# Masked maxima of short query tiles gathered in one PSUM bank, with the mask added by TensorE, and a new dealing of the pieces

## What was changed

Masked pieces of the query tiles that are 128 or 256 keys wide are taken for four or two groups together, side by side in one bank; TensorE adds the triangular mask to them with one more matmul (identity times `tri`), and VectorE reduces the bank with one plain reduction to four or two columns. Wider masked pieces stay as they were. Plain pieces of a tile now stand ahead of its masked ones. A round has 38 pieces, 11 of them for the first half, and they are dealt to the steps by two lists. Before round 0 the 11 pieces run in one go, with the normalization behind them. In the experts, the wait for the first batch's output transfer moves from the clearing of ACC to the first product of the second batch. `ident` and `tri` become float32r tiles, read as float32 where they were before.

```diff
-ITEMS = 48
+ITEMS = 38
+EARLY = 11
+
+FIRST = (7, 7, 7, 6, 4, 4, 3, 6, 6, 5, 5, 5)
+SHARE = (4, 3, 2, 2, 4, 4, 4, 4, 4, 3, 2, 2)
...
     for t in range(NT):
-        for g in range(NG):
-            if t >= 4:
-                every.append((t, g, 0, 0, CH))
-            every.append((t, g, 1, CH * (t // 4), (t % 4 + 1) * 128))
+        if t >= 4:
+            every += [(t, g, 1, 0, 0, CH) for g in range(NG)]
+        w = (t % 4 + 1) * 128
+        n = max(1, CH // w // 2 * 2)
+        every += [(t, g, n, 1, CH * (t // 4), w) for g in range(0, NG, n)]
...
     if J == 0:
-        return pieces(0, 16 + 8 * step, 24 + 8 * step) if step < 4 else pieces(1, 6 * step - 24, 6 * step - 18)
-    return pieces(J + 1, 4 * step, 4 * step + 4) if J + 1 < HEADS else []
+        own = sum(FIRST[:4])
+        first = sum(FIRST[:step])
+        return pieces(0, EARLY + first, EARLY + first + FIRST[step]) if step < 4 else pieces(1, first - own, first - own + FIRST[step])
+    first = sum(SHARE[:step])
+    return pieces(J + 1, first, first + SHARE[step]) if J + 1 < HEADS else []
...
             def reduce_pieces(some):
...
-                    src = MX[:, n % 2, 0:w]
-                    if masked:
-                        ins = dve.tensor_tensor_reduce(out=junk[:, n % 2, 0:w], in0=src, in1=tri[:, CH - w:CH], scale=1.0,
-                                                       scalar=-3.0e38, op0=ALU.add, op1=ALU.max, accum_out=M2[:, t, g, 0:1])
+                    k = 0 if masked else 1
+                    src = MX[:, n % 2, 0:groups * w]
+                    if masked and groups == 1:
+                        ins = dve.tensor_tensor_reduce(out=junk[:, n % 2, 0:w], in0=src, in1=tri[:, CH - w:CH].bitcast(F32),
+                                                       scale=1.0, scalar=-3.0e38, op0=ALU.add, op1=ALU.max,
+                                                       accum_out=M2[:, t, g, 0:1])
                     else:
-                        ins = dve.tensor_reduce(M2[:, t, g, 1:2], src, AX_X, ALU.max)
+                        ins = dve.tensor_reduce(M2[:, t, g:g + groups, k], src.rearrange("p (g q) -> p g q", g=groups),
+                                                AX_X, ALU.max)
...
             for b in range(B):
                 dve.wait_ge(s["wf"], b + 1)
-                if b:
-                    dve.wait_ge(s["out"], 16 * NC * b)
                 link(dve.memset(ACC[:, :, :], 0.0))
...
+                    if b and e == 0:
+                        dve.wait_ge(s["out"], 16 * NC)
                     tt(TA[:, 4 * c:4 * c + 4, :], tiles(MX[:, c, :]),
...
             def max_pieces(some):
...
-                    mm(MX[:, n % 2, 0:w], QTA[:, t * 128:(t + 1) * 128], KT[J // HPG][g][:, k0:k0 + w],
-                       start=True, stop=True).then_inc(s["m2"], 1)
+                    o = MX[:, n % 2, 0:groups * w].rearrange("p (g q) -> p g q", g=groups)
+                    for k in range(groups):
+                        ins = mm(o[:, k, :], QTA[:, t * 128:(t + 1) * 128], KT[J // HPG][g + k][:, k0:k0 + w],
+                                 start=k == 0, stop=groups == 1)
+                    if groups > 1:
+                        ins = mm(o[:, :, w - 128:w], identR[:, :], bc(tri[:, CH - 128:CH], groups), start=False, stop=True)
+                    ins.then_inc(s["m2"], 1)
...
-                        half = len(some) // 2
-                        max_pieces(some[half * hh:half * hh + half])
+                        half = (len(some) + 1) // 2
+                        max_pieces(some[half:] if hh else some[:half])
```

More of the change, by code:

```diff
@@ L134, in build @@
         XP = ps("XP", [128, CH])
-        ident = sb("ident", [128, 128])
-        tri = sb("tri", [128, CH])
+        identR = sb("ident", [128, 128], F32R)
+        ident = identR[:, :].bitcast(F32)
+        tri = sb("tri", [128, CH], F32R)
         wk2 = sb("wk2", [128, 128])
@@ L310, in _ @@
             link = ch.link
-            pool.memset(ident[:, :], 0.0).then_inc(s["idn"], 1)
-            pool.memset(tri[:, :], 0.0).then_inc(s["idn"], 1)
+            pool.memset(ident, 0.0).then_inc(s["idn"], 1)
+            pool.memset(tri[:, :].bitcast(F32), 0.0).then_inc(s["idn"], 1)
             pool.wait_ge(s["idn"], 2)
-            pool.affine_select(out=ident[:, :], in_=ident[:, :], compare_op=ALU.not_equal, fill=1.0, base=0,
+            pool.affine_select(out=identR[:, :], in_=identR[:, :], compare_op=ALU.not_equal, fill=1.0, base=0,
                                pattern=[[-1, 128]], channel_multiplier=1).then_inc(s["idn"], 1)
@@ L904, in reduce_pieces @@
             def reduce_pieces(some):
-                for n, t, g, masked, k0, w in some:
+                for n, t, g, groups, masked, k0, w in some:
                     dve.wait_ge(s["m2"], n + 1)
@@ L918, in stack_max @@
                 own = half_of(c)
-                dve.wait_ge(s["m2red"], J * ITEMS + (48 if c else 16))
+                dve.wait_ge(s["m2red"], J * ITEMS + (ITEMS if c else EARLY))
                 dve.wait_ge(s["ta"], 2 * J + c + 1)
@@ L1004, in _ @@
             keys_turned(0, 1, MX[:, 1, :])
-            reduce_pieces(pieces(0, 0, 8))
+            reduce_pieces(pieces(0, 0, EARLY))
             newton_begin(last)
@@ L1008, in _ @@
             normalize(last)
-            reduce_pieces(pieces(0, 8, 16))
             stack_max(0, 0)
@@ L1150, in turn_rows @@
                 for t in range(HALF):
-                    ins = pe.transpose(o[:, t * 128:t * 128 + 128], src[:, t, :], ident[:, :])
+                    ins = pe.transpose(o[:, t * 128:t * 128 + 128], src[:, t, :], ident)
                 return ins
@@ L1257, in max_turn @@
                 pe.wait_ge(s["comb"], T + 1)
-                pe.transpose(XP[0:MAXES, 0:128], MB[:, :], ident[:, :]).then_inc(s["mt"], 1)
+                pe.transpose(XP[0:MAXES, 0:128], MB[:, :], ident).then_inc(s["mt"], 1)
             def scores(U, kt):
@@ L1301, in turn_stack @@
                     t = c * HALF + i
-                    ins = pe.transpose(o[:, i * 128:i * 128 + 128], x[:, t, :, :].rearrange("p g r -> p (g r)"), ident[:, :])
+                    ins = pe.transpose(o[:, i * 128:i * 128 + 128], x[:, t, :, :].rearrange("p g r -> p (g r)"), ident)
                 return ins
@@ L1316, in max_pieces @@
             def max_pieces(some):
-                for n, t, g, masked, k0, w in some:
+                for n, t, g, groups, masked, k0, w in some:
                     J, i = n // ITEMS, n % ITEMS
-                    if i in (0, 16):
-                        pe.wait_ge(s["qta"], 2 * J + i // 16 + 1)
+                    if i in (0, EARLY):
+                        c = 1 if i else 0
+                        pe.wait_ge(s["qta"], 2 * J + c + 1)
                         if J % HPG == 0:
-                            pe.wait_ge(s["kTa"], 2 * (J // HPG) + i // 16 + 1)
-                            pe.wait_ge(s["kTd"], 2 * (J // HPG) + i // 16 + 1)
+                            pe.wait_ge(s["kTa"], 2 * (J // HPG) + c + 1)
+                            pe.wait_ge(s["kTd"], 2 * (J // HPG) + c + 1)
                     if n >= 2:
                         pe.wait_ge(s["m2red"], n - 1)
-                    mm(MX[:, n % 2, 0:w], QTA[:, t * 128:(t + 1) * 128], KT[J // HPG][g][:, k0:k0 + w],
-                       start=True, stop=True).then_inc(s["m2"], 1)
+                    o = MX[:, n % 2, 0:groups * w].rearrange("p (g q) -> p g q", g=groups)
[5 more added lines that the diff above has]
+                    ins.then_inc(s["m2"], 1)
             for c in range(NC):
@@ L1409, in _ @@
             pe.wait_ge(s["kTd"], 2)
-            max_pieces(pieces(0, 0, 8))
-            max_pieces(pieces(0, 8, 16))
+            pe.wait_ge(s["tri"], 1)
+            max_pieces(pieces(0, 0, EARLY))
             pe.wait_ge(s["norm"], UNITS)
             out_part(3, 0)
-            pe.wait_ge(s["m2red"], 16)
+            pe.wait_ge(s["m2red"], EARLY)
             turn_q(0, 1, MX[:, 1, :])
@@ L1504, in turn_out @@
                 for t in range(4):
-                    ins = pe.transpose(XP[:, t * 128:(t + 1) * 128], OV[:, t * 128:(t + 1) * 128], ident[:, :])
+                    ins = pe.transpose(XP[:, t * 128:(t + 1) * 128], OV[:, t * 128:(t + 1) * 128], ident)
                 ins.then_inc(s["ovt"], 1)
```

## What the kernel has to compute

```python
scores = jnp.einsum('bqhd,bkhd->bhqk', q, k) * scale
causal = jnp.tril(jnp.ones((S, S), dtype=bool))
scores = jnp.where(causal[None, None], scores, jnp.finfo(scores.dtype).min)
probs = jax.nn.softmax(scores, axis=-1)
attn = jnp.einsum('bhqk,bkhd->bqhd', probs, v).reshape(B, S, NH * HD)
x = x + jnp.einsum('bso,ho->bsh', attn, wo)
...
for e in range(E):
    g = jax.nn.silu(h @ w1.T) * (h @ w3.T)
    out = out + jnp.einsum('tf,hf->th', g, w2[e]) * wfull[:, e:e + 1]
```

## Where the time went without the edit

| | |
|---|---|
| median of 3 runs | 1287.48 us (1284.69 to 1287.69) |
| profiled execution | 1292.02 us, span 1290.3 us |
| busy | PE 1194.4 (93%), PEld 640.9, DVE 786.5 (61%), ACT 600.8, POOL 622.6 us |
| chain that ended last | PE 82%, DVE 8%, issue 5%, ACT 3%, POOL 2%, DMA 1% |
| 855 to 905 us (second attention) | PE 43.76, DVE 38.71, ACT 25.80 of 50 us |
| 905 to 955 us | PE 45.83, DVE 35.71, ACT 27.08 of 50 us |

### Profiler output for the unedited kernel

How to read it: one execution, slowest core, us unless ns; L and a number is a source line. 1 busy time by engine, 2 the same in 40 slices (tenths; PEclk the granted TensorE clock), 3 DMA queues, 4 the chain that set the end, 5 groups by cost and what they waited for, 6 DMA issues and landing times.

```text
span 1290.3 us, 18160 instructions
## 1 busy us (share of the span) xinstructions
PE 1194.4 (93%) x6616; PEld 640.9 (50%) x6616; DVE 786.5 (61%) x1580; ACT 600.8 (47%) x874; POOL 622.6 (48%) x457
## 2 busy tenths in 40 slices
PE   5899999999999999999999778888999988999897
PEld 3445444455445454444445344454555543665564
DVE  6666666566665566555765466677676670456445
ACT  2255654445554455544465224455556556432121
POOL 1488878678977789777889410221112112000000
PEclk8799999999999999999999779999999999999899
DMA  5000000000000000000000000000000000000000
GB/s 187 1 2 1 2 1 1 1 2 1 1 1 1 1 2 1 1 1 1 1 1 1 1 0 1 1 1 1 1 2 1 2 1 1 2 1 9 9 1 17
DMA packets 9336, 8.35 MB, mean 6 GB/s; under 512 B 3104, under 2 KB 8736, under 8 KB 8992
## 3 DMA queue, kind: packets, MB, share of 16 engines
q1 hardware_dynamic: 9248, 7.19, 1.8%
HBM read 6.01 MB, written 1.05 MB: 5 GB/s over the span
## 4 chain that ended last, share of the span: by engine, by line
PE 82%; DVE 8%; issue 5%; ACT 3%; POOL 2%; DMA 1%; SPq 0%; ACTq 0%; DVEq 0%; POOLq 0%
PE SC L1278 18%; PE PV L1289 17%; PE MX L1326 6%; PE MX L1252 6%; PE PV L1498 5%; PE SC L1554 4%; PE MX L1565 4%; PE SC L1555 4%; PE SC L1524 4%; DVE M L914 3%; PE XP L1168 2%; PE XP L1296 2%; PE XP L1235 2%; POOL TS L395 2%; DVE MC L836 2%
## 5 line engine op out<-in xcount | busy, mean ns | idle before, releaser
L395 POOL TENSOR_TENSOR TS<-TS,P 128x1024 f32<-128x1024 f32 x192 | 456.9, 2380 | 84.7 <-ACT P L505 63.8
L836 DVE TENSOR_REDUCE MC<-MX 128x2 f32<-128x1024 f32 x246 | 301.3, 1225 | 167.9 <-PE MX L1252 165.9
L505 ACT ACTIVATE P<-SC 128x1024 f32<-128x1024 f32 x256 | 249.2, 1023 | 204.1 <-PE SC L1278 202.1
L1289 PE MATMUL PV<-P,V 128*64 128x512 f32 x1024 | 246.4, 602 | 0.0
L1278 PE MATMUL SC<-QHL,KK 64*128 64x512 f32 x1024 | 165.9, 402 | 0.0
L911 DVE CUSTOM_DVE_ANT_0 TS<-MX,tri 128x128 f32<-128x128 f32 (+3 forms) x256 | 119.7, 486 | 34.7 <-PE MX L1326 32.7
L409 POOL TENSOR_SCALAR_AFFINE_SELECT P<-P 128x256 f32<-128x256 f32 x64 | 26.0, 407 | 226.0 <-ACT P L663 226.0
L914 DVE TENSOR_REDUCE M<-MX 128x1 f32<-128x512 f32 x128 | 88.4, 691 | 70.1 <-PE MX L1326 67.3
L663 ACT ACTIVATE P<-SC 128x1024 f32<-128x1024 f32 (+1 forms) x96 | 87.0, 955 | 83.8 <-PE SC L1524 83.8
L1289 PEld LDWEIGHTS PV<-P,V 128*64 128x64 f32 x1024 | 64.9, 136 | 118.3 <-issue 90.4
L1252 PE MATMUL MX<-KK,QHL 64*128 64x512 f32 x492 | 112.8, 454 | 4.4 <-DVE MC L836 3.5
(11 more groups left out here) (228 smaller groups left out, 1505.8 us busy)
## 6 DMA issues: line engine op xcount, KB each, us to landing
W13T<-in_L_ffn_w SPq DMA_DIRECT2D x1, 2048.0 KB, 8.9
X<-in_L_attn_x SPq DMA_DIRECT2D x2, 512.0 KB, 5.9
W2T<-in_L_ffn_w SPq DMA_DIRECT2D x1, 1024.0 KB, 10.0
MWB<-MR SPq DMA_DIRECT2D x64, 2.0 KB
out<-TS SPq DMA_DIRECT2D x4, 256.0 KB, 2.3
wqs<-in_L_attn_Wq SPq DMA_DIRECT2D x1, 512.0 KB, 4.1
wos<-in_L_attn_Wo SPq DMA_DIRECT2D x1, 512.0 KB, 6.1
AT<-in_L_wmod SPq DMA_DIRECT2D x1, 384.0 KB, 4.4
```

Of the source, the lines that this page charges most:

```text
L395: pool.tensor_tensor(TS[:, U % 2, :], TS[:, U % 2, :], buf1(kt), ALU.add).then_inc(s["sum"], 1)
L505: act.activation(buf1(kt), SCW[:, kt % 2, :], ACT.Exp, scale=DK ** -0.5).then_inc(s["exp"], 1)
L836: dve.tensor_reduce(MC[:, i % 2, :, i // 2], place(T, i), AX_X, ALU.max).then_inc(s["mred"], 1)
L1289: ins = mm(PV[64 * h:64 * h + 64, :], V1[b][:, kt, :], buf1(kt)[:, h * CH:(h + 1) * CH], start=(kt == 0), stop=(kt == NT - 1))
```

## On the chip

New time over old: 0.9846, so faster.

The kernel after takes 1267.45 us (median of 4 runs, 1266.48 to 1267.87) against 1287.26 us before: ratio 0.9846, 95% interval 0.9834 to 0.9857, or 19.8 us less. The prediction said 1258 us, 1238 to 1277.

What follows compares the result with a forecast made beforehand. The prediction took the second attention's row maxima to be bound by TensorE together with VectorE, through two PSUM banks. Terms: 30 (waits) - 4 (added matmuls) + 3 (experts) = 29 us less, so 1258 us, 1238 to 1277 in 8 of 10.

Steps and rivals of the forecast that it cites:

- main term: Second attention, heads 0 to 6: 40 to 45% of 70 us of waits recovered, 30 us, mostly by dealing fewer pieces.
- the dealing by load: Second attention's steps: 38 pieces for 48, two instead of four in short steps, so their waits largely go; the larger effect.
- the wait for the output: Experts, second batch: clearing ACC no longer held behind the first batch's output transfer (2.30 us); about 3 us off the path.
- counter-argument: Wide pieces make VectorE limit steps 4 to 8, mask matmuls cost 12 us, short steps await ScalarE: about 1293 us; slower 0.06.
- The 70 us of waits: Heads 0 to 6, some 310 us: TensorE's loads wait for VectorE's reductions; 42.2 us in 185 us, so about 70 us.
- VectorE's saving: Second attention's row maxima: fewer, wider plain reductions replace narrow masked ones; about 1 us of VectorE per head goes.
- The mask matmuls: TensorE, second attention: six more per head at about 0.25 us, 12 us in all, mostly inside waits; 4 us on the path.
- largest term: The 30 us recovered from the second attention's waits, credited mainly to dealing two pieces instead of four in short steps.

## Looking back

### Why the prediction was right in its direction and range, and wrong in its main term

**Main cause.** The kernel gained 19.8 us (1287.26 to 1267.45) mainly because the short masked tiles of four or two groups share one bank and one reduction. With the pieces taken single again and each step's work left as it was, the kernel took 1292.7 us: grouping is worth 25.3 us there. With an even dealing it is worth 8.2 us (1281.7 to 1273.5), and the dealing by load (which step makes which pieces) then adds 6.1 us. So grouping, together with a dealing that pays only on grouped pieces, makes 14.3 us (1281.7 to 1267.5). The other 5.6 us are the wait for the output, moved in the experts (2.4 us with that wait alone put back), and the new order with the early pieces in one go.

A single 128-wide piece makes TensorE fill a bank, VectorE read it, and TensorE wait for that, for a quarter of the work; a grouped one makes this trip once. At the dealing of the change, TensorE's loads waited 49.4 us for reductions in rounds 1 to 6 with single pieces and 34.3 us with grouped ones, TensorE was idle 24.3 and 10.6 us, and 15.4 of the 16.9 us by which these rounds differed lay in the steps that hold grouped pieces.

**The dealing by load: the step that failed.** The prediction took the dealing for the larger effect (30 us, from two pieces in place of four in the short steps) and the grouping for a small one (about 1 us of VectorE per round). Dealing alone made single pieces 11.0 us slower (1281.7 to 1292.7; 6.7 of it in rounds 1 to 6, 243.4 to 250.1); on grouped pieces it gave 6.1 us (1273.5 to 1267.5). The short steps did become shorter: from before to after, over rounds 1 to 6, steps 2, 3, 10 and 11 of the 12 lost 29.2 us (six times 1.95 + 2.91), almost what was forecast. But TensorE's idle time in them fell by 9.1 us only (11.1 to 2.0; before, not quite half of TensorE's 23.8 us of idle time lay there), and work went elsewhere: steps 0 and 1 and 4 to 7 became longer by 18.9 us (six times 1.36 + 1.34 + 0.45); steps 8 and 9 gave 1.7. The dealing by itself, on grouped pieces, took 17.8 us out of the short steps (six times 1.11 + 1.85) and put 12.7 us into steps 4, 5, 8 and 9 (six times 1.12 + 0.99).

The prediction's own counter-argument said that the wide pieces crowded into the full steps would make VectorE the limit there. Those steps did grow, but not for that reason: after the change TensorE was busy 94% of the time in steps 4 to 9 of rounds 1 to 6 (130.4 of 139.0 us) and VectorE 70%.

**The 70 us of waits: mis-sized.** The prediction added up waits of weight loads (42.2 us in 185 us) and called them part of the span. In the traces a weight load runs ahead of its matmul, so its wait partly lies under the matmul before it: in rounds 1 to 6 those waits were 56.7 us, but TensorE itself was idle 23.8 us in all. The waits fell by 22.4 us, the 40% that was forecast, the idle time by 13.1 us, and the span by 11.9 us. At an even dealing, grouping took 15.1 us off the waits (52.7 to 37.6) and 4.6 us off the same rounds (243.4 to 238.8).

**VectorE's saving.** Forecast about 1 us a round, measured 7.0 us of busy time in six rounds: right. What it left out is that a narrow piece also costs a refill of a bank (the trip above).

The masked reductions of 512, 384, 256 and 128 elements took 687, 552, 418 and 285 ns: 1.05 ns per element and some 150 ns whatever the width ((687 - 285) / 384, and 285 - 128 x 1.05), with 83 ns for reading the accumulator beside it. The Trainium skill, in "VectorE: DVE Perf Modes", section "The TRN2 errata — SBUF-src ops pay a fixed extra latency per instruction", says of VectorE and ScalarE instructions that read from SBUF that many small tiles pay a fixed cost each time, where one large tile pays it once. By that rule grouping saves this fixed part, and the trace agrees for these reductions, which read a PSUM bank and, where masked, `tri` from SBUF as well: four narrow ones of 285 ns (1140 ns) against one of 692 ns.

**The mask matmuls.** TensorE's 48 added matmuls were forecast at 12 us of work, 4 us of it on the path. Without them the kernel took 1262.2 us, so they cost 5.2 us: near the forecast.

**The wait for the output.** In the experts, the clearing of ACC for the second batch no longer waits for the first batch's output; 3 us were forecast for it. The traces show 3.3 us (2.5 us between the batches and 0.8 us of slow matmuls behind); with the wait put back the kernel took 2.4 us longer. Right.

**Round 0.** The prediction counted this round's waits with the others and made no term for TensorE's clock in it. With the maxima made in and ahead of round 0 single again and the rest grouped, the kernel took 1276.9 us, so 9.4 of the 25.3 us that grouping is worth at the change's dealing lie there. VectorE's work falls by only 2.4 us in it (50.41 to 47.97); the granted clock rises from 0.83 to 0.95. How the rest divides between TensorE's clock and the waits for banks was not tried apart.

In sum, 30 - 4 + 3 = 29 us was forecast and 19.8 measured; direction and range held, and the reason given for the largest term did not.

### What to carry to other kernels

Where two engines hand work over through two banks, fill the bank before handing it over: one wide piece costs one trip, four narrow ones cost four, and an extra matmul that makes the reduction uniform (0.11 us here) is cheap beside that. Deal work by load only after the pieces are of like size (here it cost 11.0 us on single pieces and gave 6.1 on grouped ones), and add up what the receiving steps lose (12.7 us here against 17.8 won). Size a wait by the idle time of the engine that does the work, not by the waits of weight loads that run ahead of it.

### What the hardware showed that was not expected

TensorE's clock took part in round 0. With single pieces its mean granted clock there was 0.82 to 0.84 in four profiles, with grouped ones 0.93 to 0.97; in its slow stretches it is at 1.2 GHz, else at 2.4. The eight matmuls of one part of the output projection, in round 0, took 5.69 us before and 3.59 us after (a row of the timeline of before, then of after: start us, us, engine, line, operation):

```profile
748.55 5.69 PE L1168 MATMUL XP<-AT,wos 128*128 128x512 f32 x8
```

```profile
749.42 3.59 PE L1179 MATMUL XP<-AT,wos 128*128 128x512 f32 x8
```

That example does not come from grouping: in the three kernels with single pieces in round 0, plain ones first and the early pieces in one go, the same eight took 3.60 to 3.65 us, and the slow stretches lay later in the round. Nor do single pieces always bring the low clock. Of the kernel with single pieces dealt evenly, the profiled execution was the longest of five (1287.73 us, mean granted clock 0.965 over the whole execution); the other four took 1279.7 to 1281.8 us at 0.972 to 0.974, where the kernels with grouped pieces lie too (0.971 to 0.975). With single pieces dealt by load, all nine executions had 0.960 to 0.968.

TensorE's loads and matmuls stood behind plain reductions 19.3 and 11.9 us in round 0 of before, and 16.7 and 8.8 us after the change, but with single pieces dealt by load only 15.7 and 8.0 us, at a clock of 0.83. So these waits alone do not tell where the clock falls; why it falls in round 0 stays open.
